# Causal mask of the query scores: written into PSUM by TensorE instead of added on VectorE

**Profile.** How to read it: one execution, slowest core, us unless ns; L and a number is a source line. 1 busy time by engine, 2 the same in 40 slices (tenths; PEclk the granted TensorE clock), 3 DMA queues, 4 the chain that set the end, 5 groups by cost and what they waited for, 6 DMA issues and landing times. The chain is left out here.

```text
span 1021.7 us, 25463 instructions
## 1 busy us (share of the span) xinstructions
PE 967.5 (95%) x7886; PEld 785.7 (77%) x7886; DVE 765.4 (75%) x3211; ACT 673.3 (66%) x1053; POOL 522.5 (51%) x483
## 2 busy tenths in 40 slices
PE   5499999999999999999999977999999999999997
PEld 4478788777778787787778755888888888888886
DVE  4688877787878788787778775677777777777775
ACT  3146456565656566565656555688888888888886
POOL 2138757575766667575757646433333333333330
PEclk9579989999999999999999988899999999999999
DMA  9634545444454635454454510000000000000000
GB/s 274 149 76 117 128 106 129 118 118 120 116 130 107 143 105 137 113 122 119 118 121 118 136 44 21 1 11 11 11 10 21 10 10 10 10 10 10 11 11 21
DMA packets 55152, 80.57 MB, mean 79 GB/s; under 512 B 9828, under 2 KB 40580, under 8 KB 55108
## 3 DMA queue, kind: packets, MB, share of 16 engines
q1 hardware_dynamic: 51892, 78.96, 30.7%
q10 hardware_dynamic: 3216, 1.07, 0.4%
HBM read 7.64 MB, written 4.19 MB: 12 GB/s over the span
## 5 line engine op out<-in xcount | busy, mean ns | idle before, releaser
L563 DVE CUSTOM_DVE_ANT_0 scores_q<-scores_q,mask 128x128 f32<-128x128 f32 x1008 | 323.3, 392 | 38.2 <-PE scores_q L868 29.9
L655 DVE TENSOR_TENSOR Qstack<-probs,Qstack 128x512 fp32r<-128x512 f32 x256 | 176.8, 691 | 91.9 <-ACT probs L511 90.5
L963 PE MATMUL bank<-Qstack 128*128 128x512 f32 x768 | 219.1, 394 | 4.6 <-DVE Qstack L655 4.5
L452 ACT ACTIVATE probs<-scores_k 128x1536 f32<-128x1536 f32 x126 | 183.1, 1453 | 59.0 <-PE scores_k L883 58.3
L328 POOL TENSOR_SCALAR_AFFINE_SELECT probs<-probs 128x512 f32<-128x512 f32 x256 | 158.3, 642 | 54.7 <-ACT probs L452 52.1
L963 PEld LDWEIGHTS bank<-Qstack 128*128 128x128 f32 x768 | 144.2, 189 | 38.6 <-issue 6.3
L509 ACT ACTIVATE Qstack<-scores_q,b_col 128x512 fp32r<-128x512 f32 x192 | 132.3, 689 | 45.0 <-PE scores_q L956 30.0
L563 DVE DVE_READ_ACCUMULATOR2_ANT qmax<- 128x1 f32 x1024 | 141.7, 138 | 0.7
L442 ACT ACTIVATE O<-bank 128x256 f32<-128x256 f32 x128 | 45.9, 382 | 130.1 <-PE bank L897 122.3
L511 ACT ACTIVATE probs<-scores_q,b_col 128x512 f32<-128x512 f32 x192 | 130.8, 681 | 0.0
L956 PE MATMUL scores_q<-q_hi,Qstack 128*128 128x512 f32 x384 | 123.9, 404 | 0.0
(11 more groups left out here) (160 smaller groups left out, 1746.3 us busy)
## 6 DMA issues: line engine op xcount, KB each, us to landing
Qstack<-q_hi SPq DMA_DIRECT2D x256, 128.0 KB, 2.3
Qstack<-q_lo SPq DMA_DIRECT2D x128, 128.0 KB, 2.3
rdb<-rden SPq DMA_DIRECT2D x128, 128.0 KB, 2.1
out<-probs SPq DMA_DIRECT2D x16, 256.0 KB, 2.3
w_raw<-in_L_ffn_w SPq DMA_DIRECT2D x1, 1024.0 KB, 10.8
X<-in_L_attn_x_bld SPq DMA_DIRECT2D x1, 768.0 KB, 6.7
probs<-in_L_attn_Wq SPq DMA_DIRECT2D x1, 512.0 KB, 4.2
probs<-in_L_attn_Wout SPq DMA_DIRECT2D x1, 512.0 KB, 8.0
```

The lines of the kernel that those rows point to most:

```text
L452: act.activation(Pr[(NG * u + t) % PR][:, 0:PG], bank[:, :, :].rearrange("p a q -> p (a q)"), ACT.Exp).then_inc(exp_done, 1)
L563: ins = dve.tensor_tensor_reduce(part, part, late, 1.0, MASKED, ALU.add, ALU.max, qmax[:, G * t + j, min(a_, 1):min(a_, 1) + 1])
L655: dve.tensor_tensor(h_lo[k % NH], hid[k % NH], h_hi[k % NH].bitcast(F32), ALU.subtract).then_inc(hlo_done, 1)
L963: ins = pe.matmul(sum_banks[u][:, :], ws[:, k, :], hs[k % NH], start=(k == 0 and m == 0), stop=(k == HC - 1 and m == 2))
```

**Timings so far.**

| | before |
|---|---|
| time, median of 3 runs | 1020.43 us (1019.98 to 1021.99) |
| profiled execution, its time / its span | 1023.46 us / 1021.7 us |
| PE busy in the span | 967.5 us (95%) |
| PEld busy | 785.7 us (77%) |
| DVE busy | 765.4 us (75%) |
| ACT / POOL busy | 673.3 us (66%) / 522.5 us (51%) |
| mean granted TensorE clock | 0.969 |
| L563, 200 to 500 us: masked reduction of 128x128 | 272 times, 321 ns each |
| L563, 200 to 500 us: masked reduction of 128x256 | 272 times, 463 ns each |
| L563, 200 to 500 us: read of the accumulator | 544 times, 138 ns each |
| L868, 200 to 500 us: matmul of 128 columns | 275 records, 282 ns each |
| L871, 200 to 500 us: matmul of 256 columns | 276 records, 301 ns each |

**Task.**

```python
x = x + attention(layernorm(x))      # x: (32, 256, 128), 16 heads, causal
x = x + ffn(layernorm(x))            # 8 experts of 256 hidden, gated
# attention, with a latent of 32 per token for keys and values:
attn = jnp.einsum('bqhd,bkhd->bhqk', q_blhd, k_blhd) / jnp.sqrt(HD)
mask = (jnp.arange(l)[None, :] <= jnp.arange(l)[:, None])[None, None]
attn = jax.nn.softmax(jnp.where(mask, attn, neg_inf), axis=-1)
y_blhd = jnp.einsum('bhqk,bkhd->bqhd', attn, v_blhd)
```

**Change tried.** Before, VectorE reads each head's scores with an additive mask (`tensor_tensor_reduce`) and reduces them to one column, 32 such instructions in each batch. After, TensorE first writes the 128x128 causal mask into the diagonal blocks of a bank, as an identity matmul whose moving operand is the mask repeated for 4 heads (512 columns, bank 0) or 2 heads (256 columns, banks 1 and 2), with `start=True`; the score matmuls then accumulate onto it. VectorE takes the maxima of a whole bank with one `tensor_reduce`, 12 in each batch. The identity and the mask are copied once into fp32r tiles at the start.

```diff
--- before.py
+++ after.py
@@ -99,14 +99,16 @@
         A_hi, A_lo = sb("A_hi", [P, H, C], F32R), sb("A_lo", [P, H, C], F32R)
         A_full = O[:, 0:H * C // L, :].rearrange("p t q -> p (t q)")
         Wvo = sb("Wvo", [P, NG, D], F32)
-        mask = sb("mask", [P, L])
+        mask = sb("mask", [P, P])
+        mask_r = sb("mask_r", [P, P], F32R)
+        ident_r = sb("ident_r", [P, P], F32R)
         one_t = sb("one_t", [P, NG, C], F32)
         neg_half = sb("neg_half", [P, SQ], F32)
 
         x_in = [sem(f"x_in{i}") for i in range(5)]
         wq_in, wk_in, wo_in, lat_in, ffn_in = sem("wq_in"), sem("wk_in"), sem("wo_in"), sem("lat_in"), sem("ffn_in")
         consts, zeroed = sem("consts"), sem("zeroed")
-        ones_set, selects_begun = sem("ones_set"), sem("selects_begun")
+        rounded, ones_set, selects_begun = sem("rounded"), sem("ones_set"), sem("selects_begun")
         k_zeroed, wT_ready, wT_copied, v_copied = sem("k_zeroed"), sem("wT_ready"), sem("wT_copied"), sem("v_copied")
         A_ready, A_copied, vo_ready, vo_copied = sem("A_ready"), sem("A_copied"), sem("vo_ready"), sem("vo_copied")
         var_ready, rstd_done = sem("var_ready"), sem("rstd_done")
@@ -303,8 +305,8 @@
 
                 root(0, FIRST, 1)
 
-                pool.affine_select(out=mask[:, :], in_=mask[:, :], compare_op=ALU.is_ge, fill=MASKED, base=P,
-                                   pattern=[[-1, L]], channel_multiplier=1).then_inc(consts, 1)
+                pool.affine_select(out=mask[:, :], in_=mask[:, :], compare_op=ALU.is_ge, fill=MASKED, base=0,
+                                   pattern=[[-1, P]], channel_multiplier=1).then_inc(consts, 1)
 
                 pool.affine_select(out=one_t[:, :, :].rearrange("p t (w n) -> p t w n", n=NG),
                                    in_=one_t[:, :, :].rearrange("p t (w n) -> p t w n", n=NG),
@@ -555,14 +557,10 @@
                         dve.wait_ge(scores_ready, 3 * (NG * b + t) + a_ + 1)
                         dve.sem_inc(maxima_begun, 1)
 
-                        for j in range(G) if a_ == 0 else range(2 * a_ - 2, 2 * a_):
-                            if a_ == 0:
-                                part, late = bank[:, 0, j * P:j * P + P], mask[:, P:L]
-                            else:
-                                part, late = bank[:, a_, j % 2 * L:j % 2 * L + L], mask[:, :]
-                            ins = dve.tensor_tensor_reduce(part, part, late, 1.0, MASKED, ALU.add, ALU.max,
-                                                           qmax[:, G * t + j, min(a_, 1):min(a_, 1) + 1])
-                        ins.then_inc(max_done, 1)
+                        first, n = (0, G) if a_ == 0 else (2 * a_ - 2, 2)
+                        at = G * t + first
+                        dve.tensor_reduce(qmax[:, at:at + n, min(a_, 1)], bank[:, a_, :].rearrange("p (n k) -> p n k", n=n),
+                                          axis=AX.X, op=ALU.max).then_inc(max_done, 1)
 
                 def split_max(b, r, u):
                     dve.wait_ge(mT_ready, b + 1)
@@ -694,8 +692,10 @@
                 dve.wait_ge(wlat_hi_done, 1)
                 dve.tensor_tensor(wlat_lo[:, :, :], thrice, wlat_hi[:, :, :].bitcast(F32), ALU.subtract).then_inc(wlat_done, 1)
                 token_stats(0, 0, 0, FIRST)
-                dve.wait_ge(consts, 1)
+                dve.wait_ge(consts, 2)
                 dve.tensor_scalar(neg_ident[:, :], ident[:, :], -1.0, None, ALU.mult).then_inc(neg_ready, 1)
+                dve.tensor_copy(ident_r[:, :], ident[:, :])
+                dve.tensor_copy(mask_r[:, :], mask[:, :]).then_inc(rounded, 1)
                 dve.wait_ge(rstd_done, 1)
                 normalize(0)
                 normalize(1)
@@ -710,7 +710,6 @@
                 token_stats(4, 3, 2 * SQ, SQ // 2)
                 dve.wait_ge(rstd_done, 2)
                 normalize(2)
-                dve.wait_ge(consts, 3)
                 for t in range(NG):
                     maxima(0, t)
                 split_max(0, 0, 0)
@@ -862,14 +861,18 @@
                             pe.wait_ge(max_done, 3 * (NG * b + t - before) + a_ + 1)
                         if t == 0 and a_ == 0 and later(b, 1):
                             pe.wait_ge(m_done, b)
+                        n = G if a_ == 0 else 2
+                        diagonal = bank[:, a_, :].rearrange("p (n k) -> p n k", n=n)[:, :, -P:]
+                        pe.matmul(diagonal, ident_r[:, :], mask_r[:, :].unsqueeze(1).to_broadcast([P, n, P]),
+                                  start=True, stop=False, skip_group_check=True)
                         for j in range(G) if a_ == 0 else range(2 * a_ - 2, 2 * a_):
                             h = G * t + j
                             if a_ == 0:
                                 ins = pe.matmul(bank[:, 0, j * P:j * P + P], Qs[u][0:KS, h, 0:P], Ls[u][0:KS, 0:P],
-                                                start=True, stop=True)
+                                                start=False, stop=True, skip_group_check=True)
                             else:
                                 ins = pe.matmul(bank[:, a_, j % 2 * L:j % 2 * L + L], Qs[u][0:KS, h, P:L], Ls[u][0:KS, :],
-                                                start=True, stop=True)
+                                                start=False, stop=True, skip_group_check=True)
                         ins.then_inc(scores_ready, 1)
 
                 def scores_T(b, t, u):
@@ -1006,6 +1009,7 @@
                 queries_rest(1, 0)
                 queries_rest(1, 1)
                 pe.wait_ge(ones_set, 1)
+                pe.wait_ge(rounded, 1)
                 pe.wait_ge(vo_copied, 1)
                 for t in range(NG):
                     pe.wait_ge(q_stacked[0][t], 16 * 3)
```

**Effect.** Run time went up by 2.5%.

The changed kernel takes 1046.12 us (median of 4 runs, 1044.84 to 1047.88) against 1020.20 us before (median of 4 runs): 25.9 us slower, a ratio of 1.0253 with a 95% interval of 1.0232 to 1.0274. The profiled execution took 1044.84 us with a span of 1043.1 us.

The account below looks back on a forecast made before the run. TensorE was taken to bound the attention stage: 1.9 us added less 0.8 returned, net +1.1 us per batch, 35 us over 32 batches, plus 1 us once; 1020.4 + 36, rounded down to 1055 us, range 1036 to 1073.

Parts of the forecast that it names:

- the engine and the side: Attention stage: TensorE, busy 293.53 us between 200 and 500 us, is the fuller engine and gets work; slower by over 0.2%, chance 0.91.
- the cost added on TensorE: Attention loop: mask matmuls add 0.47 us per head group, 1.9 us per batch, 60 us over 32 batches.
- what is given back, and by whom: Attention loop: shorter maxima on VectorE free banks sooner, closing about 0.8 us of TensorE waits per batch, at most 1.3.
- 0.25 of the 0.75 us: Four 128-column score matmuls at 311.70: they hold the sequence for 0.75 us, estimated at 0.5 without waiting for maxima.
- the 0.28 us of idle time behind the reciprocal: TensorE before 306.78: 0.28 us idle behind VectorE's reciprocal, listed among the waits for maxima.
- The sum: Attention loop: net of added and returned time, +1.1 us per batch, 35 us over 32 batches.
- a later start: Start of normalization: it comes later, behind the mask and two copies, adding about 1 us once.
- The reductions: VectorE, per batch: 32 masked reductions and their accumulator reads become 12 plain ones of 512 columns, 0.6 to 0.7 us each.

**Why the prediction was right in sign and range, and where it was wrong.**

**The main cause.** The kernel got slower because TensorE's sequence of matmuls sets the period of the attention loop (the time per batch in its steady part), and the mask matmuls lengthen it. Removing them alone from the changed kernel takes the time from 1046.12 to 1014.31 us and the period from 18.56 to 17.61 us. Adding them to the kernel with its old masked reductions gives 1051.47 us. The work taken off VectorE, 2.8 us of busy time per batch, is worth nothing to the period without the mask matmuls (17.61 us with either kind of reduction) and 0.07 us with them.

**Right: the engine and the side.** The prediction was 1055 us (its own terms add up to 1056.4), with 1036 to 1073 us as its range; measured are 1046.12. It read from the windows that TensorE was the fuller engine (293.53 of 300 us) and that work was moving onto it.

**Right on balance: the cost added on TensorE.** The prediction priced a batch at 1.9 us, from 0.23 us per matmul of 512 columns and 0.12 per one of 256. In the changed kernel the twelve mask matmuls hold TensorE for 2.33 us, as some stand behind matmuls of another kind and take 0.34 instead of 0.23 us, or 0.17 and 0.21 instead of 0.12. But the score matmuls behind them then take less: four of 128 columns 0.40 us instead of 0.46 to 0.50. Between the end of the sums and the transposition of the next tokens, with a short copy in place of the reciprocal in both kernels so that nothing waits there, TensorE's own work is 1.78 us without and 2.28 us with three mask matmuls of 0.63 us, 0.50 us more. Where the mask matmuls were issued twice, the second copies cost 1.81 us per batch. So 1.9 us is close to what they add to TensorE's own work. The Trainium skill, in TensorE: Matmul & The Clock Gate, section "Wait — 56ns, not 53.3ns?", puts the distance of back-to-back matmuls at 215.7 ns for 512 columns at 2.4 GHz; the distance of 0.23 us here is close to it, and the 0.34 us is a mask matmul that isn't between its like.

**The step that failed: what is given back, and by whom.** The prediction said that TensorE waits for the maxima, that shorter maxima free the banks sooner, and that about 0.8 us per batch of such waits would close, at most 1.3. It took 0.25 of the 0.75 us that four 128-column score matmuls hold TensorE for such a wait. It was one, but it stood in front of another that ended later: without the mask matmuls and with short maxima those four matmuls take 0.40 us, and the next pair, which waits for ScalarE to take the queries out of PSUM, takes 0.83 us instead of 0.49. The stretch is 1.58 us long in both. The prediction also counted the 0.28 us of idle time behind the reciprocal among the waits that shorter maxima close. The reciprocal itself (1.76 us) sets that one: without the mask matmuls and with the short maxima the idle time was still 0.29 us. These two rows give 0.53 us of the 0.8; no row stood behind the rest. In the steady part the shorter maxima gave back nothing: without mask matmuls the period is 17.61 us with the plain reductions and with the masked ones alike.

**What happened instead.** The mask matmuls themselves filled those two waits. Three of them, 0.63 us, lie between the sums and the transposition of the next tokens, a stretch that was 2.23 us before and 2.28 after. Two, 0.40 us, lie where TensorE waits for ScalarE, 1.58 us before and 1.59 after. So 1.03 of 2.33 us lengthened the two stretches by only 0.06 us together. The wait in the first was 0.45 us (2.23 us against 1.78 with the short copy). The second I estimate at 0.4 to 0.5 us: with the mask matmuls issued twice that stretch is TensorE's own work, 1.87 us, and without their four, 0.77 us, it is 1.10 us, a little more where no mask matmul shortens the score matmuls, against 1.58. The other 1.30 us were paid, less about 0.3 us by which score matmuls around them took less time: before, the groups of four 128-column scores outside these stretches took 0.46 and 0.50 us, after 0.40 each, and the pairs of 256 columns give the rest. Added up in the other way, 1.9 us of own work less about 0.9 of filled waits, it comes out at the same. The period grew by 0.95 us. The proof for the first stretch: with a short copy in place of the reciprocal the kernel before gets 0.38 us per batch faster (1007.33 us), and the changed kernel, in which mask matmuls fill that time, 0.02 us (1041.61 us).

**The sum, and the luck in it.** Predicted were +1.1 us per batch and 35 us; measured +0.95 us per batch, which would be 29.5 us over 31 batches. The 0.8 us counted as given back came close to the 0.9 us that the mask matmuls filled, but they are not the waits for maxima that it named as given back: that the number came out within 9 us of the measured one is in part luck. Outside the steady part the profiled pair lost some of the 29.5 us: one batch of the kernel before ran partly at 1.2 GHz (21.13 us instead of 17.6), its first and last two batches were slow as well, and the part behind the loop was 2 us shorter in the changed kernel. Together that makes about the 21.4 us by which the profiled pair differs. The medians differ by 25.9 us, and no trace shows where the other 4.5 us lie. The 1 us that the prediction set for a later start did not come: TensorE's wait for ScalarE ahead of the first scores ends at 37.43 us against 37.54, and the first transposition of maxima is at 49.84 us against 50.02. Without mask matmuls that transposition comes at 46.95 us; so at the start the shorter maxima do pay, about 3 us, and the mask matmuls, in a stretch with a granted clock of 0.50, take it back.

**The reductions.** Estimated at 0.6 to 0.7 us for 512 columns, they took 681 ns. In the Trainium skill, VectorE: DVE Perf Modes, section "The perf-mode tier table (the rule you actually need)", `tensor_reduce` is listed at 1x, the lowest mode, for every type and memory. The trace is in line with it: the two forms here, of four heads and of two, take 676 and 683 ns for 512 columns, and none is faster. What the longer instructions save is in the distances between starts on VectorE: one plain reduction of 512 columns holds it for 0.60 us, where four masked ones of 128 columns held it for 1.0 us and two of 256 columns for 0.77 us.

**What to carry to other kernels.**

Before counting a wait as returned, look at the next thing that waits in the same stretch: a shortened wait often only uncovers the one behind it, and the length of the whole stretch, from one fixed event to the next, tells which engine sets it. Work added to the fullest engine was nearly free here in the stretches that another engine sets and was paid elsewhere, so price it stretch by stretch; a second dose (1.81 us per batch against 0.95 for the first) shows how much free time is left. A busy share of 98% on TensorE still held about 0.9 us of waiting in a batch of 17.6, of which the records show 0.4 as idle, since overlapping records cover the rest. The Trainium skill says in Perfetto Trace Analysis, section "Identifying the Most-Contended Engine", that the matmul busy share is not a good measure of how close TensorE is to roofline. The trace agrees, with 293.53 us busy in 300 beside that waiting.

**What was not expected of the hardware.**

- A matmul's distance depends on its neighbours. The four 128-column score matmuls take 0.50 us behind the narrow matmuls of the weighing and 0.39 to 0.40 us behind a mask matmul of 512 columns, which itself takes 0.34 us there instead of 0.23. Cutting that mask matmul from 512 to 128 columns saved 0.12 us of 0.63 over the five matmuls, where the columns alone would be 384 of 1024.
- The granted clock fell twice in the loop of the kernel before. From 145 to 155 us it was 0.67 and 0.65, behind a batch start in which TensorE sat idle for 0.28 us and then for 0.71 us behind a DMA; that batch took 3.5 us more. From 590 to 604 us, in the last batch, it was 0.88, 0.50 and 0.92, and TensorE was busy for 3.15 of the first 5 us. In the profile of the changed kernel it stayed at 1.00 from 60 us to the end of the loop at 627. No run isolates what made it fall.
